# Causal attention heads: products of probabilities with values issued for one step or for two steps at a time

### What is the reference?

```python
sx = jnp.einsum('bsh,ndh->bnsd', x, hl_w) + hl_b[None, :, None, :]
q = jnp.einsum('bnsd,neod->bneso', sx, wq)
k = jnp.einsum('bnsd,nod->bnso', sx, wk)
v = jnp.einsum('bnsd,nod->bnso', sx, wv)
causal = jnp.where(jnp.tril(jnp.ones((s, s), bool)), 0.0, -jnp.inf).astype(x.dtype)
scores = jnp.einsum('bnesd,bntd->bnest', q, k) * d ** 0.5 + causal
att = jax.nn.softmax(scores, axis=-1)
qkv = jnp.einsum('bnest,bntd->bnesd', att, v)
```

### What was edited?

The schedule closes one waiting step at a time, as soon as more than `DELAY` wait, where before it closed two as soon as more than `DELAY + 1` waited. Events of the two other queues (`late`, `mixing`) and the turning back of a finished unit keep their pace by the parity of the step.

```diff
-                if len(waiting) > DELAY + 1:
-                    self._close(ev, waiting.pop(0), waiting.pop(0))
+                if len(waiting) > DELAY:
+                    self._close(ev, waiting.pop(0))
                 maxima(goal)
         while waiting:
-            self._close(ev, waiting.pop(0), waiting.pop(0))
+            self._close(ev, waiting.pop(0))
...
-    def _close(self, ev, a, b):
-
-        ev += [a, b]
-        _, w, j, _k = b
-        for _ in range(1 + (len(self.late) > 5)):
+    def _close(self, ev, a):
+
+        ev.append(a)
+        _, w, j, _k = a
+        if j % 2 or len(self.late) > 5:
             self._pop(ev, self.late)
-        for _ in range(2):
-            self._pop(ev, self.mixing)
-        if self.owed is not None:
+        self._pop(ev, self.mixing)
+        if self.owed is not None and j % 2:
             self._turn_back(ev)
         if j == GT * (self.units[2 * w][1] + 1) - 1:
             self.owed = w
```

### What did one profiled run look like?

How to read it: one execution, slowest core, us unless ns; L and a number is a source line. 1 busy time by engine, 2 the same in 40 slices (tenths; PEclk the granted TensorE clock), 3 DMA queues, 4 the chain that set the end, 5 groups by cost and what they waited for, 6 DMA issues and landing times. The chain is left out here.

```text
span 5066.9 us, 81939 instructions
## 1 busy us (share of the span) xinstructions
PE 4407.2 (87%) x29008; PEld 2568.5 (51%) x29008; DVE 3414.5 (67%) x5380; ACT 2907.1 (57%) x4561; POOL 1137.2 (22%) x1938
## 2 busy tenths in 40 slices
PE   7778879967999999999999999989758878785998
PEld 3666668853333333333333333333358875574665
DVE  8885669965656666656655666656289976886554
ACT  6654467745565566666666665555445654564555
POOL 6100000013322112232133221444300000003555
PEclk9998999988999999999999999999879998897999
DMA  2660124410000000000000000000034410491000
GB/s 92 244 241 0 55 95 166 166 54 1 1 1 1 1 1 1 1 1 1 1 1 1 1 1 1 1 1 1 1 150 166 166 63 0 189 331 44 0 0 17
DMA packets 33685, 285.75 MB, mean 56 GB/s; under 512 B 5989, under 2 KB 14069, under 8 KB 16810
## 3 DMA queue, kind: packets, MB, share of 16 engines
q1 hardware_dynamic: 33450, 282.82, 15.2%
HBM read 280.71 MB, written 2.10 MB: 56 GB/s over the span
## 5 line engine op out<-in xcount | busy, mean ns | idle before, releaser
L2100 DVE TENSOR_REDUCE l1f_pm<-banks 128x1 f32<-128x512 f32 (+3 forms) x2304 | 1376.5, 641 | 764.3 <-PE banks L1758 459.5
L1900 ACT ACTIVATE l1f_PT<-banks 128x512 f32<-128x512 f32 (+3 forms) x2304 | 1136.5, 563 | 829.9 <-PE banks L1784 621.8
L1800 PE MATMUL banks<-l1f_PT,l1f_V 128*64 128x512 f32 (+3 forms) x4608 | 1052.5, 578 | 0.0
L1758 PE MATMUL banks<-l1f_kT,l1f_qT 96*128 96x512 f16 (+3 forms) x2304 | 776.2, 368 | 19.0 <-DVE l1f_pm L2100 14.9
L1784 PE MATMUL banks<-l1f_qT,l1f_kT 99*128 99x512 f16 (+3 forms) x2304 | 690.7, 366 | 20.9 <-ACT l1f_PT L1900 18.9
L1800 PEld LDWEIGHTS banks<-l1f_PT,l1f_V 128*64 128x64 f32 x4608 | 283.0, 137 | 507.4 <-issue 257.1
L1758 PEld LDWEIGHTS banks<-l1f_kT,l1f_qT 96*128 96x128 f16 x2304 | 224.8, 99 | 474.1 <-DVE l1f_pm L2100 211.7
L1784 PEld LDWEIGHTS banks<-l1f_qT,l1f_kT 99*128 99x128 f16 x2304 | 216.2, 98 | 257.0 <-ACT l1f_PT L1900 139.4
L1342 PE MATMUL banks<-l2g_R,l2a_PT 128*128 128x129 f32 x2048 | 257.9, 279 | 31.4 <-ACT l2a_PT L1273 27.7
L1342 PEld LDWEIGHTS banks<-l2g_R,l2a_PT 128*128 128x128 f32 x2048 | 241.0, 193 | 44.8 <-ACT l2a_PT L1273 38.4
L1342 PE MATMUL banks<-l1g_R,l1a_PT 128*128 128x129 f32 x2048 | 252.3, 276 | 11.1 <-PE banks L1327 9.0
(11 more groups left out here) (449 smaller groups left out, 7906.8 us busy)
## 6 DMA issues: line engine op xcount, KB each, us to landing
l0a_tiles<-adjT_dram SPq DMA_DIRECT2D x32, 2048.0 KB, 8.1
l1a_tiles<-adj_dram SPq DMA_DIRECT2D x32, 2048.0 KB, 8.0
l2a_tiles<-adj_dram SPq DMA_DIRECT2D x32, 2048.0 KB, 8.0
l3a_tiles<-adjT_dram SPq DMA_DIRECT2D x32, 2048.0 KB, 8.2
l3f_w<-L_ffn_w_dram SPq DMA_DIRECT2D x2, 1364.0 KB
out_dram<-x_nat SPq DMA_DIRECT2D x1, 2048.0 KB, 8.7
l2f_w<-L_ffn_expert_w_dram SPq DMA_DIRECT2D x3, 384.0 KB, 5.4
l0f_w<-L_ffn_W_dram SPq DMA_DIRECT2D x1, 1024.0 KB, 5.6
```

The lines of the kernel that those rows point to most:

```text
L1758: last = nc.tensor.matmul(bank[:, 0:width], h.qT[0:STACK, u // QS % QBUFS, e, r * P:(r + 1) * P], h.kT[0:STACK, n % 2, c * GW:c * GW + wid ...
L1800: last = nc.tensor.matmul(core.psum[OUT][ee * VW:(ee + 1) * VW, lo:GW], h.V[:, n % 2, j, :], h.PT[:, k % SLOTS, ee, lo:GW], start=(j == 0) ...
L1900: nc.scalar.activation(h.PT[:, k % SLOTS, ee, lo:GW], core.psum[b % SCORE_BANKS][:, lo:GW], ACT.Exp, scale=ROOT).then_inc(s["exped"], 1)
L2100: nc.vector.tensor_reduce(h.pm[:, r, c:c + 1], ring_bank(x)[:, 0:width], AX.X, ALU.max).then_inc(s["m_read"], 1)
```

### What were the times without the change?

| | before |
|---|---|
| median of 3 runs | 5067.87 us (5054.1 to 5068.64) |
| profiled execution, its own time | 5068.65 us |
| span of the profile | 5066.9 us |
| TensorE busy, share of the span | 4407.2 us, 87% |
| VectorE busy | 3414.5 us, 67% |
| ScalarE busy | 2907.1 us, 57% |
| GpSimd busy | 1137.2 us, 22% |
| products of the heads (line 1800), TensorE | 4608 records, 1052.5 us |
| maxima's scores (line 1758), TensorE | 2304 records, 776.2 us |
| transposed scores (line 1784), TensorE | 2304 records, 690.7 us |

### What did the forecast say?

The prediction took TensorE to bound the stage of the causal heads: 132 us for 576 more blocks of products, minus 40 us of waits given back, about 90 us slower, gave 5158 us, range 5080 to 5205 us.

### Did it help?

The edit cost 1.4% of the run time.

| | before | after |
|---|---|---|
| median | 5067.45 us (4 runs) | 5135.61 us (4 runs, 5132.97 to 5138.11) |
| ratio, 95% interval | | 1.0139 [1.0124, 1.0154] |
| profiled execution, its own time; span | 5068.65 us; 5066.9 us | 5138.11 us; 5136.3 us |
| first to last start of the heads' products | 1193.9 to 3649.6 us | 1189.4 to 3719.3 us |

The kernel became 68 us slower. The stage between the first and the last product grew from 2455.7 to 2529.9 us, by 74 us, so all of the loss lies there; it also begins 4.5 us earlier, since the schedule closes the first step one step sooner.

A forecast was written before the change was run, and what follows sets the result against it.

The forecast's parts named there:

- The bound: Stage of the causal heads, 1193.9 to 3649.6 us: TensorE bounds it, busy 192.27 of 200 us, so its own sequence sets the time.
- The price of a block: TensorE's blocks of products: each costs 0.23 us beyond its passes; 576 more blocks add 132 us.
- What came back: TensorE's waits for ScalarE and VectorE: evenly spread scores and maxima give back 40 us of 95 us idle.
- The rival of the prediction: Blocks of products: 0.23 us is burst-caused waiting, the split is free, half the idle time goes; about 5020 us; faster: 0.1.

### Why was the prediction right, and where its size was off?

The main cause: each time TensorE goes from matmuls over all 128 columns to matmuls over 64 and back, it pays about 0.23 us, and the change makes it do so about 1150 times instead of about 575. The same change of order, tried with the products made over 128 columns, made the kernel 74 us faster (5798.12 to 5724.48 us); with 64 columns it makes it 68 us slower. The difference, 142 us, is what some 575 more switches cost, 0.25 us each, if the waits give back as much in both pairs of kernels; TensorE's idle time in the stage fell by 41.5 us with 64 columns and by 39.5 us with 128. Up to 12 of the 74 us can come from the clock, which stood at 1.2 and not 2.4 GHz for 46.3 and then 23.1 us of the stage with 128 columns, and for 70.4 and 70.9 us with 64. So this estimate is 0.23 to 0.25 us.

- **The bound.** The prediction took TensorE as what bounds this stage, and held that its own sequence sets the time. Right: after the change it is busy 2440 of 2545 us there.
- **The price of a block.** It read 0.23 us from one block: 1.87 us where the passes need 1.72, and 0.08 us more on the way in. Right, if a little low: over all blocks whose steps are 512 wide, at the full granted clock, the medians are 1.870 us for two steps and 1.012 us for one, where passes of 0.43 us need 1.72 and 0.86, and a block starts 0.31 us after a score matmul where products over 128 columns start after 0.22. That is 0.15 and 0.09, so 0.24 us for each block. Cutting 553 of the 574 blocks in two, without spacing the scores, cost 111 us (5178.74 us), 0.20 us a cut, while TensorE's idle time shrank by 33 us. The prediction left open what the price is for. Products over 128 columns, with fp16 and fp32 alternating as before, show none of it: the load behind the block starts 0.43 us ahead of its matmul. Products over 64 columns that run one after the other and not side by side show all of it: 5985.48 us against 5724.48, 0.227 us a block. Nor does the price need a change of type: with fp32 matmuls over more than 64 columns ahead of a block or behind it, the way in is longer by 0.10 us and the way out by 0.15, as with fp16 ones (lines at the end). So it belongs to the change of width, and neither to the type nor to running side by side. The Trainium skill, in "TensorEngine Tiling (Array Packing)", Key Properties, says that changing the tiling mode, not just the tile, drains the engine; the traces agree, with the load that starts only when the block is over and with the 0.23 us.
- **What came back: the term that was mis-sized.** The prediction gave back 40 us, since it took much of the idle time for waits on the side bank that the change would hardly touch. Some 64 us came back, 132 less the 68 measured (70 us with 574 more blocks at 0.24 us each), and up to 74 us with 128 columns, where no price hides it. The forecast of 90 us came out a little nearer than this term alone would have it, because the price was low as well. Two things were missed. The side bank's waits did move: TensorE's idle time ahead of the work that uses this bank fell from 109 to 73 us. The transposed maxima waited 19.1 us behind one of ScalarE's copies before and 3.6 us after, though the gate's product took over 11.8 us of such waiting. And the scores' waits on exponentials were larger than the 18.9 us listed as idle, since a short wait disappears under the recorded tail of the matmul ahead: from starts in the trace, one transposed score of 512 columns follows another by 0.263 us on average before (239.5 us for 911 such pairs) and by 0.223 us after (199.9 us for 896). That is about 36 us, of which the idle time can show 18.9 at most.
- **A new wait** ate into it: 21.6 us in 24 places, in which a unit's first product waits for the copy of the sums of the unit before.
- **The rival of the prediction**, that the 0.23 us is waiting caused by the burst and that the split costs nothing, fell: with the bursts of scores left alone and only the blocks cut, the kernel took 111 us more.

The exact share of each wait in what came back stays open: no run took away one of them alone. Nor was the 64-column form tried with fp16 operands, so the price is shown for fp32 products alone.

### What carries over to other kernels?

Where a stage alternates between matmuls over the whole array and matmuls over half its columns, count the switches and read the price off one block: its length to the next matmul less its passes, plus the longer way in (here 0.23 to 0.24 us). Group the narrow matmuls, but expect the grouping to bunch the work that feeds other engines: here pairs saved some 132 to 138 us of switching and cost some 64 to 70 us of waiting. A wait shorter than a matmul's recorded tail is not listed as idle; compare the distances between starts.

### What did the runs show of the hardware?

- The load behind a block of 64-column products did not run ahead: it started with its matmul (2532.48 us after the change), where behind 128-column products it started 0.43 us ahead (2537.44 for 2537.87 us).
- Side by side, the two halves take little more than half the time: a step's four fp32 passes take 1.01 us in two halves and 1.86 us in one half, both with the price of the switch in them.
- Leaving the half-width form costs the same whether an fp16 or an fp32 matmul follows. In the trace of before, the block ahead of the fp32 transpositions of line 1809 took from 2501.79 to 2503.66 us, again 1.87 us, and so did blocks ahead of the gate's fp32 products:

```profile
2001.47 1.94 PE L1800 MATMUL banks<-l1f_PT,l1f_V 128*64 128x512 f32 x8
2003.33 1.05 PE L1826 MATMUL banks<-l1f_gw,l1f_atT 128*128 128x4 f32 x8
```

- Entering it costs the same behind an fp32 matmul. From two fp32 passes over 96 columns to the first product it is 0.96 us after the change, and 0.86 us in the kernel with the products over 128 columns, one step at a time:

```profile
2012.42 1.02 PE L1732 MATMUL banks<-x_normedT,l1f_hlw 128*96 128x512 f32 x2
2013.38 1.08 PE L1799 MATMUL banks<-l1f_PT,l1f_V 128*64 128x512 f32 x4
```

```profile
1465.43 1.02 PE L1732 MATMUL banks<-x_normedT,l1f_hlw 128*96 128x512 f32 x2
1466.29 1.88 PE L1800 MATMUL banks<-l1f_PT,l1f_V 128*128 128x512 f32 x4
```
